# Second expert bias moved from TensorE's products to an add on VectorE, in a routed two-layer graph kernel

## The chip, the cores and the metric

The kernel runs on one core of a Trainium2 chip. The metric is the device time of one execution in microseconds (us). A core has TensorE (PE in the rows; its weight loads are PEld), VectorE (DVE), ScalarE (ACT), GpSimd (POOL) and SyncE (SP), which here only issues transfers. SBUF is the on-chip memory, PSUM the eight banks (128 partitions x 512 numbers of 32 bits) into which TensorE writes.

## The reference, cut to what matters

```python
# layer 0 and layer 1 are each a graph convolution and a feed-forward part; 64 graphs of 256 nodes, 256 features
x = x + gnn0(layernorm(x), adj, ...)
x = x + ffn0(layernorm(x), ...)           # shared MLP and 4 gated experts
x = x + gnn1(layernorm(x), adj, ...)      # the last convolution
x = x + ffn1(layernorm(x), ...)           # 8 experts, of which each token takes 2:

def _moe(tokens, router_w, w1, b1, w2, b2):
    probs = softmax(tokens @ router_w.T)
    rw, re = top_k(probs, 2)
    rw = rw / rw.sum(-1)
    combine = zeros((N, 8)).at[arange(N)[:, None], re].set(rw)
    out = tokens
    for e in range(8):
        h = gelu(tokens @ w1[e] + b1[e])
        y = h @ w2[e] + b2[e]             # b2: the bias that the change is about, (8, 256)
        out = out + combine[:, e:e + 1] * y
    return out
```

## The kernel before, in words

**Products in three parts.** Every 32-bit product is made of three TensorE products (the function mm3, lines 1385 to 1387): each operand is split into a high part, written by ScalarE, and a low part, which VectorE makes as the value less the high part. So names end in h and l: w1h and w1l are the weights of the eight experts, gTh and gTl a tile's turned rows, hTh and hTl its turned hidden values.

**First stage.** 32 pairs of graphs run through a pipeline of 36 steps (over_steps; each engine has its own function step). In one step pair k is in its first convolution (A), pair k-1 in the first feed-forward part (B), pair k-2 in the second convolution (C_; its results are the jobs M1g0 and M1g1, one PSUM bank each), pair k-3 in the last layer norm (D_, "3") and pair k-4 in the routing (E_). ScalarE scales M1g0 and M1g1 in place (conv_out, line 547), VectorE adds them to x (residual, line 781), GpSimd makes the root of the variance (power), and later sends the normed rows of a pair to two tables in main memory (routed), one for each token's first expert and one for its second: eight indirect transfers for a pair (send, lines 1319 and 1324). In step 33 (STEPS - 3) SyncE loads the eight experts' weights, ScalarE makes the high half of w2 (weights_high, line 591: two instructions that wait for these loads), in step 34 VectorE makes its low half (weights_low, line 1015). After the last step VectorE computes, from the counts of rows for each expert, the table of tiles (make_table), with the experts of eight tiles packed into one number (packs_i); it also folds the layer norm's shift into w1 and splits it.

**Second stage.** 272 tiles of 128 rows, of one expert each, in 136 units of two tiles (UT); units 0 to 67 belong to each token's first expert (r is 0), units 68 to 135 to the second (r is 1). Each engine runs over the units in over_units, a hardware loop whose body holds 16 units, so that t counts turns and u is 0 to 15. A unit u goes through:

- SyncE loads its rows (line 499), eight buffers ahead; TensorE turns them (rows_turned, line 1609, out<-cst,g); ScalarE writes gTh (line 708), VectorE gTl (1223)
- TensorE's first product (first_product), 12 instructions into bank 2 or 3; ScalarE's gelu (line 713, hf)
- TensorE turns it (hidden_turned, line 1609, out<-cst,hf); ScalarE writes hTh (718), VectorE hTl (1229)
- TensorE's second product (second_product) into bank 6 or 7. Ahead of the 6 instructions of each tile stands one more (line 1628): ones_r times b2r, which writes the bias. b2r is a tile of 128 partitions, zero but for row 0 (the high parts of b2) and row 1 (the low parts)
- ScalarE weighs it (weighted, line 726 for r 0, 730 for r 1). For r 0 VectorE adds the token's own row (finish, line 1239), then GpSimd sends the two tiles' rows to the output (send_back, line 1354; for r 1 line 1357, adding to what is there)

In a turn of TensorE's unit(u) stand hidden_turned(u), first_product(u+1), rows_turned(u+2) and second_product(u). An engine works its instructions off in the order written, and each wait is on a semaphore counted by units. TensorE reads which experts its next four units have (pack_of, line 331, packs_i) between the two tiles of every fourth second product.

**What b2 needs before.** ScalarE's queue loads b2 (line 699); VectorE splits it (lines 975 and 977, in other_biases, at step 0); SyncE writes both parts to main memory (keep_biases, line 443) and waits for them there, ahead of its loads of step 1; in step 34 VectorE zeroes b2r (line 1115, 128 x 2048); after all rows of the first table have landed SyncE loads b2r's two rows (line 492), and TensorE waits for these ahead of its first unit.

Of the kernel before, what the change touches and what calls it, by code (L numbers as in the profile page):

```python
# [8 lines left out]
fp32 = mybir.dt.float32  # L9
# [3 lines left out]
ALU = mybir.AluOpType  # L13
# [81 lines left out]
def build(nc, a, out):  # L95

    routed = [nc.dram_tensor(f"routed{r}", (E1 * CAP + E1 * P, ROW), fp32, kind="Internal").ap() for r in range(2)]
    bias_parts = nc.dram_tensor("bias_parts", (2, E1, D), fp32, kind="Internal").ap()

    ctx = ExitStack()  # L100
    with ctx:
# [42 lines left out]
        mb_stage = keep("mb_stage", [E1, D], fp32, stage_stack)  # L144
        mb_hi = keep("mb_hi", [E1, D], f32r, stage_stack)
        mb_lo = keep("mb_lo", [E1, D], f32r, stage_stack)
# [59 lines left out]
        b2r = kc("b2r", [P, E1 * D], f32r)  # L206
# [25 lines left out]
        mb_kept = sem("mb_kept")  # L232
# [37 lines left out]
        dve_setup, act_steps, a_done, b_steps, mb_steps = (sem(n) for n in ("dve_setup", "act_steps", "a_done", "b_steps", "mb_steps"))  # L270
        b2_clear = sem("b2_clear")
# [130 lines left out]
        def _(sp):  # L402
# [36 lines left out]
            def keep_biases():  # L439

                sp.wait_ge(mb_steps, 1)
                for i, part in enumerate((mb_hi, mb_lo)):
                    sp.dma_start(bias_parts[i], part[:, :].bitcast(fp32)).then_inc(mb_kept, 16)

# [9 lines left out]

            def step(k):
                d, nxt = ago(k, 3), ago(k, -1)
                if k[1] == 0 and k[2] == STEPS - 3:
                    load_experts()
                if starts(k):
# [11 lines left out]
                if k[1] == 0 and k[2] == 0:  # L471
                    keep_biases()
# [16 lines left out]
            sp.wait_ge(mb_kept, 2 * 16)  # L489
            sp.wait_ge(b2_clear, 1)  # L490
            for i, row in enumerate((0, 1)):
                sp.dma_start(b2r[row:row + 1, :].bitcast(fp32), bias_parts[i].rearrange("(a e) n -> a (e n)", a=1)).then_inc(m_loaded, 16)
# [20 lines left out]
        def _(act):  # L513
# [79 lines left out]
            def step(k):  # L593
# [71 lines left out]
                if k[1] == 0 and k[2] == STEPS - 3:  # L665
                    weights_high(0)
                    weights_high(1)
                if last:
                    nc.scalar.activation(warm[:, :], minus_half[:, 0:1], ACT.Gelu)
                if A:  # L670
                    if k[1] == 0 and k[2] == 0:
                        act.wait_ge(w_ready, 7)
                        act.wait_ge(mb_kept, 2 * 16)
# [5 lines left out]
                if C_:  # L679
                    conv_out("M1", c, 1, dsc[slot(c)][:, 2, :])  # L680

# [17 lines left out]
            act.dma_start(mb_stage[:, :], a["b2"]).then_inc(bias_loaded, 16)  # L699
# [20 lines left out]
            def weighted(t, u, r):  # L720
                n, v, q = unit_of(t, u), u % V2, u % U
                act.wait_ge(out_full, n + 1)
# [28 lines left out]
        def _(dve):  # L751
# [218 lines left out]
            def other_biases():  # L970

                dve.wait_ge(bias_loaded, 16 * 10)
# [734 lines left out]
```

## Time and profile before

| | us |
|---|---|
| median of 3 runs | 1912.15 (1910.86 to 1916.37) |
| the profiled execution | 1920.5 |
| its span, first to last instruction | 1918.7 |
| PE busy in the span | 1796.4 (94%) |
| DVE busy | 1389.0 (72%) |
| ACT busy | 1219.4 (64%) |
| POOL busy | 1051.3 (55%) |
| mean granted clock of TensorE | 0.959 of full |

A time in a row is in us from the span's start, a mean in ns. Busy shares overlap; they tell how full an engine is, not what sets the end. "idle before <- X" is the time an engine stood still ahead of an instruction and what ended it; "issue" is idle time with no cause in the profile. The names in a row are out<-in without buffer numbers. Busy times of PE overlap in a pipeline, so the distance of two starts is what an instruction takes of the path. One slice of the page's line by slices is a fortieth of the span, 48 us.

### The profile page before, as it was taken

To read this page: it belongs to the slowest core of one execution; us is meant where nothing else is said; L and a number is where in the kernel's file an instruction comes from. 1 tells how busy PE (TensorE), PEld (TensorE's weight loads), DVE (VectorE), ACT (ScalarE), POOL (GpSimd) and SP (SyncE) were. 2 spreads that over 40 slices of the span, in tenths; PEclk is the share of its full clock that TensorE was granted. 3 is DMA by queue.
4 is the path that set the end of the run, shared out by engine and by line. 5 is a ranking of instruction groups with operands and counts; after the bars stand their busy time and mean duration, and the time that the engine had idled before them with its cause. 6 is when DMAs were issued, how large, how long until landed. Compare 5 with 4: busy or idle time off the path is not lost.

```text
span 1918.7 us, 43985 instructions
## 1 busy us (share of the span) xinstructions
PE 1796.4 (94%) x12967; PEld 1663.4 (87%) x12968; DVE 1389.0 (72%) x4252; ACT 1219.4 (64%) x2553; POOL 1051.3 (55%) x1344
## 2 busy tenths in 40 slices
PE   4699999999999999999999999975999999999997
PEld 3589899889889889898898999863999999999997
DVE  4688889898898888889988888768555555333332
ACT  3566777677777677767766777542565656555564
POOL 2432556555556565656555555535344444777777
PEclk8899999999999999999999999985999999999999
DMA  4301111211121122112111211033344434677775
GB/s 109 90 1 45 46 46 54 82 46 46 55 81 46 47 60 75 46 46 84 51 47 48 86 46 35 32 125 116 120 126 125 127 122 147 120 130 126 124 129 68
DMA packets 125283, 151.21 MB, mean 79 GB/s; under 512 B 17904, under 2 KB 112667, under 8 KB 125085
## 3 DMA queue, kind: packets, MB, share of 16 engines
q1 hardware_dynamic: 84902, 79.92, 15.7%
q0 software_dynamic: 38784, 67.82, 14.4%
q8 instruction: 96, 1.57, 0.3%
q10 hardware_dynamic: 1402, 1.08, 0.2%
q14 instruction: 99, 0.81, 0.2%
HBM read 76.69 MB, written 74.15 MB: 79 GB/s over the span
## 4 chain that ended last, share of the span: by engine, by line
PE 63%; DVE 17%; ACT 10%; issue 6%; POOL 3%; DMA 0%; ACTq 0%; SPq 0%; DVEq 0%; POOLq 0%
PE bank L1385 17%; PE bank L1387 16%; PE bank L1386 16%; PE bank L1609 6%; DVE st L798 3%; ACT xnA L555 3%; ACT xnB L555 2%; PE bank L1628 2%; DVE xlA L774 2%; ACT xhA L533 2%; PE bank L1397 1%; DVE hl L761 1%; ACT ATh L523 1%; DVE x L781 1%; PE bank L1516 1%
## 5 line engine op out<-in xcount | busy, mean ns | idle before, releaser
L1324 POOL DMA_INDIRECT routed<-pay,idx x248 | 253.6, 1023 | 87.4 <-issue 87.4
L1275 POOL TENSOR_TENSOR vp<-mv,ln_eps 128x4 f32<-128x4 f32 x128 | 25.7, 201 | 485.2 <-DVE mv L803 485.2
L1357 POOL DMA_INDIRECT out<-ysb,isel x136 | 211.7, 1557 | 68.3 <-issue 50.2
L1229 DVE TENSOR_TENSOR hTl<-bank,hTh 128x512 fp32r<-128x512 f32 x136 | 94.1, 692 | 200.3 <-ACT hTh L718 200.3
L1354 POOL DMA_INDIRECT out<-ysb,isel x136 | 134.0, 985 | 170.5 <-DVE ysb L1239 145.6
L718 ACT ACTIVATE hTh<-bank 128x512 fp32r<-128x512 f32 x136 | 81.3, 598 | 219.6 <-PE bank L1609 219.6
L1279 POOL TENSOR_TENSOR rs<-vp,minus_half 128x4 f32<-128x4 f32 (+1 forms) x128 | 171.1, 1337 | 17.7 <-DVE vp L813 10.2
L798 DVE BATCH_NORM_STATS2 st<-x 128x6 f32<-128x256 f32 x512 | 178.1, 409 | 2.5 <-DMA x<-in_x 2.4
L1385 PE MATMUL bank<-w1h,gTh 128*128 x544 | 166.4, 306 | 0.4
L1223 DVE SCALAR_TENSOR_TENSOR gTl<-bank,gTh 128x512 fp32r<-128x512 f32 x136 | 94.0, 691 | 99.0 <-ACT gTh L708 97.7
L1385 PE MATMUL bank<-xThB,w0h 128*128 128x512 f32 x384 | 161.2, 420 | 1.5 <-DVE hl L761 1.1
L1387 PE MATMUL bank<-w1h,gTl 128*128 x544 | 154.9, 285 | 0.0
L1386 PE MATMUL bank<-w1l,gTh 128*128 x544 | 154.7, 284 | 0.0
L1385 PE MATMUL bank<-w1h,hTh 128*128 x544 | 153.7, 283 | 0.0
L1386 PE MATMUL bank<-w1l,hTh 128*128 x544 | 153.7, 282 | 0.0
L1387 PE MATMUL bank<-w1h,hTl 128*128 x544 | 153.5, 282 | 0.0
L1387 PE MATMUL bank<-xThB,w0l 128*128 128x512 f32 x384 | 152.0, 396 | 0.0
L1386 PE MATMUL bank<-xTlB,w0h 128*128 128x512 f32 x384 | 151.8, 395 | 0.0
L761 DVE SCALAR_TENSOR_TENSOR hl<-bank,hh 128x512 fp32r<-128x512 f32 x192 | 128.8, 679 | 11.2 <-ACT hh L523 11.1
L523 ACT ACTIVATE hh<-bank 128x512 fp32r<-128x512 f32 x192 | 112.0, 597 | 36.8 <-PE bank L1387 36.7
L547 ACT ACTIVATE bank<-bank,dsc 128x256 f32<-128x256 f32 x256 | 100.4, 441 | 34.3 <-PE bank L1387 34.3
L1385 PE MATMUL bank<-ATh,xhA 128*128 128x256 f32 x256 | 87.1, 340 | 24.5 <-DVE xlA L774 17.0
(264 smaller groups left out, 6681.0 us busy)
## 6 DMA issues: line engine op xcount, KB each, us to landing
g<-routed SPq DMA_DIRECT2D x272, 130.5 KB, 2.4
adj<-in_adj SPq DMA_DIRECT2D x31, 512.0 KB, 5.6
x<-in_x SPq DMA_DIRECT2D x31, 512.0 KB
out<-ysb,isel POOLq DMA_INDIRECT x272, 3.6
routed<-cst SPq DMA_DIRECT2D x32, 130.5 KB, 5.1
routed<-pay,idx POOLq DMA_INDIRECT x256, 4.5
w1l<-in_w SPq DMA_DIRECT2D x16, 256.0 KB, 5.9
adj<-in_adj ACTq DMA_DIRECT2D x1, 512.0 KB, 5.1
```

Of the source, the lines that this page charges most:

```text
L523: nc.scalar.activation(dst, ps[BANK[job]][:, :], func).then_inc(hi_done[BANK[job]], 1)
L547: ins = nc.scalar.activation(half, half, ACT.Relu, scale=d[:, t:t + 1])
L761: ins = V.scalar_tensor_tensor(out=dst, in0=bank[:, :], scalar=0.0, in1=hi, op0=op, op1=ALU.subtract)
L798: ins = V.bn_stats(st[q][:, t, :], src[:, t, :])
L1279: G.tensor_tensor(rs[q][:, 0:cols], vp[q][:, 0:cols], minus_half[:, 0:cols], ALU.pow).then_inc(pow_ready[q], 1)
L1324: G.indirect_dma_start(out=routed[i], out_offset=bass.IndirectOffsetOnAxis(ap=idx[s][:, i, t:t + 1], axis=0), in_=pay[s][:, t, :], in_offs ...
L1354: G.indirect_dma_start(out=out, out_offset=at, in_=ysb[q][:, i, :], in_offset=None, bounds_check=TOK - 1, oob_is_err=False).then_inc(retur ...
L1357: G.indirect_dma_start(out=out, out_offset=at, in_=ysb[q][:, i, :], in_offset=None, bounds_check=TOK - 1, oob_is_err=False, compute_op=ALU ...
L1385: mm(o, left[0], right[0], start=start, stop=False)
L1386: mm(o, left[0], right[1], start=False, stop=False)
L1387: return mm(o, left[1], right[0], start=False, stop=stop)
L1609: ins = turn(ps[bank][:, c0:c0 + P], src(i, k), ident)
```

## The change

b2 is no longer multiplied in. It is loaded once, the same 2048 numbers to each of the 128 partitions, into a tile b2_rows that lies where b2r lay; VectorE adds the right 256 of them to each tile's result in PSUM (add_bias), and ScalarE's weighted waits for that instead of for the product. VectorE now needs each tile's expert: it reads four packed numbers at the start of every 16 units. b2_rows is loaded by SyncE in step 34, once the last pair's M1g1 has been added to x. The split of b2, its way through main memory and the zeroing of b2r are gone. Besides, weights_high of step 33 is written behind that step's conv_out of M1g1, not ahead of its step's norm.

```diff
@@ -203,7 +199,7 @@
         HALF_W = E1 * KD * D
-        b2r = kc("b2r", [P, E1 * D], f32r)
+        b2_rows = kc("b2_rows", [P, E1 * D])
         U, UT, V2 = 8, 2, 2
@@ -436,12 +431,6 @@
-            def keep_biases():
-
-                sp.wait_ge(mb_steps, 1)
-                for i, part in enumerate((mb_hi, mb_lo)):
-                    sp.dma_start(bias_parts[i], part[:, :].bitcast(fp32)).then_inc(mb_kept, 16)
-
             def load_experts():
@@ -452,10 +441,18 @@
+            def load_second_bias():
+
+                last = (None, 0, PAIRS - 1)
+                sp.wait_ge(bank_free[BANK["M1g1"]], val(last, USES[BANK["M1g1"]], USE["M1g1"] + 1))
+                sp.dma_start(b2_rows[:, :], a["b2"].rearrange("(a e) n -> a (e n)", a=1).to_broadcast([P, E1 * D])).then_inc(m_loaded, 16)
+
             def step(k):
...
                     load_experts()
+                if k[1] == 0 and k[2] == STEPS - 2:
+                    load_second_bias()
                 if starts(k):
@@ -468,8 +465,6 @@
                     load(nxt)
-                if k[1] == 0 and k[2] == 0:
-                    keep_biases()
                 if k[1] == 0 and k[2] == 1:
@@ -486,10 +481,6 @@
             sp.sem_inc(a_done, 1)
-            sp.wait_ge(mb_kept, 2 * 16)
-            sp.wait_ge(b2_clear, 1)
-            for i, row in enumerate((0, 1)):
-                sp.dma_start(b2r[row:row + 1, :].bitcast(fp32), bias_parts[i].rearrange("(a e) n -> a (e n)", a=1)).then_inc(m_loaded, 16)
             sp.wait_ge(padded, (R + E1) * 16)
@@ -662,15 +653,11 @@
                         nc.scalar.activation(gh[:, i, :], ps[BANK[f"G{i}"]][:, :], ACT.Copy).then_inc(gh_ready, 1)
-                if k[1] == 0 and k[2] == STEPS - 3:
-                    weights_high(0)
-                    weights_high(1)
                 if last:
...
                         act.wait_ge(w_ready, 7)
-                        act.wait_ge(mb_kept, 2 * 16)
                     norm(a, "1", x[slot(a)], xnB)
@@ -678,6 +665,9 @@
                     conv_out("M1", c, 1, dsc[slot(c)][:, 2, :])
+                if k[1] == 0 and k[2] == STEPS - 3:
+                    weights_high(0)
+                    weights_high(1)
@@ -696,7 +686,6 @@
-            act.dma_start(mb_stage[:, :], a["b2"]).then_inc(bias_loaded, 16)
             degrees((None, 0, 0))
@@ -719,7 +708,7 @@
                 n, v, q = unit_of(t, u), u % V2, u % U
-                act.wait_ge(out_full, n + 1)
+                act.wait_ge(bias_added, n + 1)
                 for i in range(UT):
@@ -969,12 +958,10 @@
-                dve.wait_ge(bias_loaded, 16 * 10)
+                dve.wait_ge(bias_loaded, 16 * 9)
                 V.tensor_copy(brow[:, :], bstage[:, FOLDED:FOLDED + P]).then_inc(dve_setup, 1)
-                V.tensor_copy(ohi[:, :], ostage[:, :])
-                V.tensor_copy(mb_hi[:, :], mb_stage[:, :]).then_inc(dve_setup, 1)
+                V.tensor_copy(ohi[:, :], ostage[:, :]).then_inc(dve_setup, 1)
                 dve.wait_ge(dve_setup, 5)
-                V.tensor_tensor(mb_lo[:, :], mb_stage[:, :], mb_hi[:, :].bitcast(fp32), ALU.subtract).then_inc(mb_steps, 1)
                 V.tensor_copy(btmp[LOW_ROW:LOW_ROW + 1, :], brow[LOW_ROW:LOW_ROW + 1, :].bitcast(fp32)).then_inc(dve_setup, 1)
@@ -1112,7 +1099,6 @@
                     dve.wait_ge(rstd_ready["3"], PAIRS)
-                    V.memset(b2r[:, :].bitcast(fp32), 0.0).then_inc(b2_clear, 1)
                     weights_low(0)
@@ -1246,9 +1232,24 @@
+            PER = PACK // UT
+            pack = []
+
+            def add_bias(t, u):
+                v = u % V2
+                experts = [nc.vector.snap((pack[u // PER] >> (3 * (u % PER * UT + i))) & (E1 - 1)) for i in range(UT)]
+                dve.wait_ge(out_full, unit_of(t, u) + 1)
+                for i, e in enumerate(experts):
+                    half = ps[6 + v][:, i * D:(i + 1) * D]
+                    ins = V.tensor_tensor(half, half, b2_rows[:, bass.ds(e * D, D)], ALU.add)
+                ins.then_inc(bias_added, 1)
+
             def unit(t, u, r):
+                if u == 0:
+                    pack[:] = loaded(mybir.EngineType.DVE, packs_i, t * (LONG // PER), LONG // PER if not isinstance(t, int) or t < LAST else (UNITS - LAST * LONG) // PER, E1 ** PACK - 1)
                 if comes(t, u, 2):
                     rows_low(t, u, 2)
+                add_bias(t, u)
                 if comes(t, u, 1):
@@ -1257,6 +1258,8 @@
             hidden_low(0, 0, 0)
+            dve.wait_ge(table_ready, 2)
+            dve.wait_ge(m_loaded, 16)
             over_units(dve, unit)
@@ -1624,12 +1627,10 @@
                     o = ps[bank][:, i * D:(i + 1) * D]
-                    if w == 1:
-                        mm(o, ones_r[:, 0:P], b2r[:, bass.ds(e * D, D)], start=True, stop=False)
                     for k in range(KD):
...
                         c = bass.ds(e * (KD * D) + (w * E1 * KD + k) * D, D)
-                        ins = mm3(o, (h[:, cols], l[:, cols]), (w1h[:, c], w1l[:, c]), w == 0 and k == 0, k == KD - 1)
+                        ins = mm3(o, (h[:, cols], l[:, cols]), (w1h[:, c], w1l[:, c]), k == 0, k == KD - 1)
                 ins.then_inc(full, 1)
@@ -1675,7 +1676,6 @@
             pe.wait_ge(mw_ready, 4)
-            pe.wait_ge(m_loaded, 2 * 16)
             rows_turned(0, 0, 0)
```

Line numbers of the changed kernel differ from those before (VectorE's 1223, 1229, 1235 and 1239 are 1209, 1215, 1221 and 1225 in it, ScalarE's 547 and 591 are 538 and 582, TensorE's 1385 to 1387, 1609 and 1643 are 1388 to 1390, 1612 and 1644).

**VectorE in the second stage, one unit of r 0 (u is 1).** Before:

```order
L1223 SCALAR_TENSOR_TENSOR gTl<-bank,gTh 128x512 [waits gT_hi]
L1229 TENSOR_TENSOR hTl<-bank,hTh 128x512 [waits hT_hi]
L1235 CAST isel<-g 128x2 [waits returned1]
L1239 SCALAR_TENSOR_TENSOR ysb<-g,bank 128x256 [waits y_scaled]
L1239 SCALAR_TENSOR_TENSOR ysb<-g,bank 128x256
L1222 REGISTER_ALU [waits y_ready,sel_ready]
```

With the change:

```order
L1209 SCALAR_TENSOR_TENSOR gTl<-bank,gTh 128x512 [waits gT_hi]
L1244 REGISTER_ALU [waits out_full]
L1244 REGISTER_ALU
L1244 ISA
L1244 TENSOR_TENSOR bank<-bank,b_rows 128x256
L1244 REGISTER_ALU x2
L1244 ISA
L1244 TENSOR_TENSOR bank<-bank,b_rows 128x256
L1215 TENSOR_TENSOR hTl<-bank,hTh 128x512 [waits hT_hi]
L1221 CAST isel<-g 128x2 [waits returned1]
L1225 SCALAR_TENSOR_TENSOR ysb<-g,bank 128x256 [waits y_scaled]
L1225 SCALAR_TENSOR_TENSOR ysb<-g,bank 128x256
```

Two adds (b_rows is b2_rows), each behind three register instructions, have come between gTl and hTl, and the first of these register instructions holds the wait for the second product.

**TensorE in the second stage, the second product's first tile.** Before:

```order
L1609 MATMUL bank<-cst,g 128x128 x3
L1628 REGISTER_ALU [waits y_ready,hT_lo]
L1628 ISA
L1628 MATMUL bank<-b2r,ones_r 128x256
L1385 ISA
L1385 MATMUL bank<-w1h,hTh 128x256
L1386 REGISTER_ALU
```

With the change:

```order
L1612 MATMUL bank<-cst,g 128x128 x3
L1388 REGISTER_ALU [waits y_ready,hT_lo]
L1388 ISA
L1388 MATMUL bank<-w1h,hTh 128x256
L1389 REGISTER_ALU
```

The product with b2r is gone, and with it one register instruction; the same wait now stands ahead of the first product with w1h.

**ScalarE at the end of step 33.** Before:

```order
L582 ACTIVATE xT<-bank 128x512 x2
L547 ACTIVATE bank<-bank,dsc 128x256 x2
L591 ACTIVATE w1h<-w1l 128x2048 x2
L547 ACTIVATE bank<-bank,dsc 128x256 x2
L616 ACTIVATE ch_ex<-ch_key 128x64
```

With the change:

```order
L573 ACTIVATE xT<-bank 128x512 x2
L538 ACTIVATE bank<-bank,dsc 128x256 x4
L582 ACTIVATE w1h<-w1l 128x2048 x2
L607 ACTIVATE ch_ex<-ch_key 128x64
```

The two instructions on M1g1 have moved ahead of the two that make w2's high half.

## Rows read from the trace of the kernel before

**Rows 1.** The page: granted clock of TensorE in 40 slices, in tenths

```profile
PEclk8899999999999999999999999985999999999999
```

**Rows 2.** Groups by line: line engine op, out<-in xcount | busy, mean ns | idle before

```profile
L1628 PE MATMUL bank<-b2r,ones_r 128*128 x272 | 91.1, 335 | 10.3 <-issue 7.1 <-DVE hTl L1229 2.3
```

**Rows 3.** The lines 1354 and 1357: ns min/median/max, first and last start

```profile
L1354 POOL DMA_INDIRECT out<-ysb,isel x136: 982/985/997, 1352.4 to 1633.3; - x136
...
L1357 POOL DMA_INDIRECT out<-ysb,isel x136: 1554/1557/1588, 1636.6 to 1912.7; - x136
```

**Rows 4.** Timeline of PE, from 1800 and from 1896: start us, us, engine line op

```profile
1808.88 0.28 PE L1628 MATMUL bank<-b2r,ones_r 128*128 x1
1809.00 0.28 PE L1385 MATMUL bank<-w1h,hTh 128*128 x1
...
1896.34 0.60 PE L1609 MATMUL bank<-cst,hf 128*128 128x128 f32 x4
...
1900.32 0.60 PE L1609 MATMUL bank<-cst,hf 128*128 128x128 f32 x4
```

**Rows 5.** Timeline of all engines, 1500 to 1512

```profile
1499.99 0.99 ACT L726 ACTIVATE bank<-bank,g 128x256 f32<-128x256 f32 x2
...
1501.02 0.87 DVE L1239 SCALAR_TENSOR_TENSOR ysb<-g,bank 128x256 f32<-128x256 f32 x2
...
1502.26 0.69 DVE L1223 SCALAR_TENSOR_TENSOR gTl<-bank,gTh 128x512 fp32r<-128x512 f32 x1 [0.38 <-ACT gTh L708]
...
1502.72 0.28 PE L1387 MATMUL bank<-w1h,hTl 128*128 x1
...
1504.11 0.69 DVE L1229 TENSOR_TENSOR hTl<-bank,hTh 128x512 fp32r<-128x512 f32 x1 [1.16 <-ACT hTh L718]
...
1505.21 0.36 PE L1628 MATMUL bank<-b2r,ones_r 128*128 x1
```

**Rows 6.** Timeline of POOL in the second half

```profile
1642.29 1.56 POOL L1357 DMA_INDIRECT out<-ysb,isel  x1 [0.30 <-issue]
...
1804.21 1.56 POOL L1357 DMA_INDIRECT out<-ysb,isel  x1 [0.56 <-issue]
```

**Rows 7.** Line 331, reads of numbers into registers (PEldq: TensorE's sequencer)

```profile
L331 PEldq FUSED_REGOPS  x70: 46/151/156, 1340.0 to 1887.0; - x70
...
L331 PEldq TENSOR_LOAD <-packs_i x41: 297/315/752, 1355.4 to 1886.6; - x41
```

**Rows 8.** The chain that ended last, 1225 to 1350: start us, us, what

```profile
1285.50 3.62 ACT w1h L591 x2
...
1328.99 0.29 SPq L492
...
1337.06 1.13 PE bank L1609 x4
```

**Rows 9.** Timeline of PE between the stages

```profile
1285.73 0.28 PE L1387 MATMUL bank<-w0h,ZlY 128*128 128x256 f32 x1
...
1288.81 1.85 PE L1496 MATMUL bank<-rW,xT 128*128 128x8 f32 x16
```

**Rows 10.** Timeline of POOL, then of DVE, in the same stretch

```profile
1301.60 4.04 POOL L1324 DMA_INDIRECT routed<-pay,idx  x1 [0.30 <-issue]
...
1292.51 0.16 DVE L852 COPY ch_lg<-bank 128x32 f32<-128x32 f32 x1
...
1300.90 1.76 DVE L1115 MEMSET b2r<- 128x2048 f32 x1 [0.37 <-issue]
1302.59 4.42 DVE L1015 TENSOR_TENSOR w1l<-w1l,w1h 128x2048 fp32r<-128x2048 f32 x2
...
1329.88 4.48 DVE L1015 TENSOR_TENSOR w1l<-w1l,w1h 128x2048 fp32r<-128x2048 f32 x2
```

**Rows 11.** The chain that ended last, 0 to 75

```profile
8.19 0.35 ACTq L699
...
43.49 0.41 DVE mb_lo L977
```

More of the change, by code:

```diff
@@ L97, in build @@
     routed = [nc.dram_tensor(f"routed{r}", (E1 * CAP + E1 * P, ROW), fp32, kind="Internal").ap() for r in range(2)]
-    bias_parts = nc.dram_tensor("bias_parts", (2, E1, D), fp32, kind="Internal").ap()
     ctx = ExitStack()
@@ L143, in build @@
         otmp = keep("otmp", [16, D], fp32, stage_stack)
-        mb_stage = keep("mb_stage", [E1, D], fp32, stage_stack)
-        mb_hi = keep("mb_hi", [E1, D], f32r, stage_stack)
-        mb_lo = keep("mb_lo", [E1, D], f32r, stage_stack)
         stage_stack.close()
@@ L231, in build @@
         w_loaded, w_hi, w_ready = sem("w_loaded"), sem("w_hi"), sem("w_ready")
-        mb_kept = sem("mb_kept")
+        bias_added = sem("bias_added")
         bias_loaded, rows_in = sem("bias_loaded"), sem("bias_rows_in")
@@ L268, in build @@
         out_full, y_scaled, y_ready, sel_ready = sem("out_full"), sem("y_scaled"), sem("y_ready"), sem("sel_ready")
-        dve_setup, act_steps, a_done, b_steps, mb_steps = (sem(n) for n in ("dve_setup", "act_steps", "a_done", "b_steps", "mb_steps"))
-        b2_clear = sem("b2_clear")
+        dve_setup, act_steps, a_done, b_steps = (sem(n) for n in ("dve_setup", "act_steps", "a_done", "b_steps"))
         mask_turned, mask_loaded, held = sem("mask_turned"), sem("mask_loaded"), sem("held")
```

## The prediction

> **What bounds the kernel now.** I read the chain of waits first, then the second stage's unit in the timelines, then the stretch between the stages. From about 1347 to 1908 the kernel runs its 136 units, and TensorE's clock is at its full level there (2.4 GHz, a granted clock of 9 tenths or more in every slice from the twenty-ninth on) [rows 1]. There TensorE starts one instruction right behind another: the product with b2r at 1808.88 is followed 0.12 us later by the next [rows 4]. Its busy time of 91.1 us for 272 instructions with a mean of 335 ns [rows 2] is pipelined time; the path only gives 0.12 each. An undisturbed unit takes 1900.32 - 1896.34 = 3.98 [rows 4]. The average is longer, since TensorE itself stops for its reads of packed numbers: the sends of the first half run from 1352.4 to 1633.3, 67 units of 4.17, those of the second from 1636.6 to 1912.7, 67 units of 4.09 [rows 3] (a last send stands 1.3 and 1.9 behind its unit's first). VectorE and ScalarE wait for TensorE in every unit, and TensorE hardly ever for them (2.3 us in all ahead of line 1628, [rows 2]). Between the stages the chain is another: M1g1 of the last pair, its norm, GpSimd's 24 sends, the landing, SyncE's loads [rows 8].
>
> **The products removed.** 272 products with b2r go, at 0.12 each [rows 4]: **-32.6**. I assume that the first product behind the turns inherits the slower start (0.36 at 1505.21, [rows 5]) of the one with b2r, so that nothing more is won there.
>
> **The adds, and what covers them.** Two VectorE instructions of 128x256 come into each unit. Nearest is ysb's pair, also 256 wide with one PSUM operand, 0.87 for two [rows 5]. In the unit shown the second product ends at T = 1502.72 + 0.28 = 1503.00. The adds need three register instructions first (0.046 each for one operation, [rows 7]), so they run from about T+0.25 to T+1.12. hTl, next on VectorE, started at T+1.11 anyway, since it waits for ScalarE, and hTh ended just before; so weighted, next on ScalarE, hardly starts later. hTl ends at 1504.80 and TensorE wants it at 1505.21: 0.41 of slack [rows 5]. Queued behind the add's wait are hTl, and behind that ysb and the next gTl; TensorE waits for the first and the last. Cost in the average unit: nothing, as long as the round closes in time. The round in the first half is gTl 0.69, adds 0.87, a handoff of 0.04, and from weighted to the next gTl 1502.26 - 1499.99 = 2.27 [rows 5]: 3.87, against a new mean unit of 4.17 - 0.24 = 3.93. That is nearly even. I take +1.0 for jitter. Lower bound nothing; upper bound in the first rival.
>
> **The packed numbers.** Once in 16 units VectorE reads four: one read at 0.315 and four conversions of 0.151 make 0.92 (at most 0.752 + 4 x 0.156 = 1.38) [rows 7]. It stands ahead of gTl, and 0.41 is covered, so 0.5 shows, in 8 turns (the first is part of the start): **+4.1**. Bounds: nothing, if TensorE's own read at the same place covers it; 8 x 0.97 = 7.8. The Trainium skill (DMA: Bandwidth & Descriptors, Latency and other measured facts) gives a read into registers a floor of some 0.6 us; by it this term would be 8 x (0.6 + 0.6 - 0.41) = 6.3, while TensorE's reads here have a median of 0.315, and the sum goes by these.
>
> **Weights' high halves behind M1g1.** Before, ScalarE made w2's high halves from 1285.50 to 1289.12 and only then M1g1 [rows 8], though TensorE had ended M1g1 at 1285.73 + 0.28 = 1286.01 [rows 9]. Now M1g1 goes 3.0 earlier, and with it the sum, the norm and, behind it in GpSimd's order, the sends. The high halves come later, but VectorE wants them only at 1302.59. The routing gains less: VectorE's copy of the logits at 1292.51 can't start before TensorE's products end at 1288.81 + 1.85 = 1290.66 [rows 9, 10], so 1.8. That also moves VectorE's last split, which ends at 1329.88 + 4.48 = 1334.36 and frees TensorE [rows 10], to 1332.5. The rows of unit 1 (1337.06) land 3.0 earlier, and 0.6 more since SyncE no longer issues two transfers at 1328.99 [rows 8]: 1333.5. TensorE's first turn takes 1.13 from 1332.5 on, so the second begins at 1333.7: **-3.3**. The zeroing of 1.76 [rows 10] goes too, but behind it TensorE's logits are what is late, so it adds nothing. Bounds: 1.8, if the split stays last, and 4.5.
>
> **b2_rows.** 1 MB over SyncE's queue, where only weight loads stand ahead and nothing behind until the counts; it has from about 1287 to the first add, 60 us. Nothing.
>
> **The start.** ScalarE's queue issues one transfer less, 0.35, ahead of its first work, and VectorE loses the split of b2, 0.41 and a cast ahead of it of about 0.25: both are on the chain [rows 11]. **-1.0**. SyncE's wait for that split goes; its loads of step 1 were not late.
>
> **The end.** The last unit has nothing to hide the adds: weighted starts about 1.1 later. **+1.0** (0 to 2.5).
>
> Sum: -32.6 - 3.3 - 1.0 + 4.1 + 1.0 + 1.0 = **-30.8**. Against the profiled execution's own 1920.5 that is 1889.7. The median of the runs shown is 8.4 lower, as this execution was a long one; I carry the same difference over: 1912.15 - 30.8 = **1881**.
>
> **Rival 1: VectorE's round sets the first half.** Each add is a dynamic-address instruction behind three register ones. If these don't run while VectorE computes, and the adds don't overlap (0.48 each), the round is 0.69 + 2 x (0.48 + 0.14) + 0.04 + 2.27 = 4.24. At the middle, 4.05, the first half gains 0.12 in a unit, not 0.24: 8 us less, **1889**; at 4.24 21 less, **1902**. For it: the even count above. Against it: other pairs on VectorE do overlap, and it had idle time ahead of hTl in every unit. The sign to look for is TensorE waiting for hTl or gTl. Chance 0.25.
>
> **Rival 2: GpSimd sets the second half.** Most of its units there have 0.56 idle ahead of the first send, as at 1804.21, which with 0.30 and two sends of 1.56 makes 3.98 [rows 6]. If that idle time belongs to GpSimd, only 0.11 of 0.24 is won in 68 units: 9 less, **1890**. Against it: behind 1638 it had a backlog and sent seven in a row with 0.30 ahead of each, as at 1642.29, 1.86 each, 3.73 for a unit [rows 6], while TensorE's new mean is 3.85. Chance 0.1.
>
> **Rival 3, slower: the adds hold GpSimd's sends.** Between the stages one send took 4.04 where the steady ones take 0.99 [rows 3, 10] while VectorE zeroed b2r and then subtracted inside SBUF. If the adds do that too, GpSimd needs 3.73 + 0.87 = 4.60 for a unit of the second half where 4.09 was the mean: +35 there, and the other terms give back about 15: **1932**. It decides from a hold of 0.36 in a unit. Against it: in the first half sends run beside VectorE's instructions that read SBUF and PSUM, and 136 of them lie between 982 and 997 ns [rows 3]. The Trainium skill (SBUF — State Buffer, SBUF: two separate sides) says that a VectorE instruction with two SBUF inputs, or in a two-port mode, locks out GpSimd for its whole length; an add with one PSUM operand is neither. By that rule, the steady sends agree, and the stretched one beside the subtraction does too. Chance 0.04.
>
> **Chances and range.** The forecast has 0.58, the rivals 0.25, 0.1 and 0.04, and 0.03 is left for mixtures, such as rivals 1 and 2 at their worst. Down, with no cost for reads, jitter and end and the stretch between the stages at its upper bound, 38.1: 1874; I take 1873. Up, rival 1 reaches to 1902 and rival 2 to 1890; I take 1899. A measurement of this kernel tells about 0.3% (6 us) from no change. Faster by more than that 0.92, within it 0.03 (rival 1 at its worst with more), slower 0.05 (rival 3 and a round beyond 4.3).
>
> **What would show it.** Right: no product with b2r, undisturbed units of 3.74 in both halves, 3.9 on average; TensorE without waits for hTl but at the first unit of a turn; adds of 0.87 for two that begin some 0.25 behind the second product; sends still 0.99 and 1.56; M1g1 scaled right behind TensorE; w1h behind it; the second turn of rows some 4 us earlier. Wrong: waits on hTl or gTl in most units of the first half (rival 1), GpSimd back to back through the second with VectorE ready long before (rival 2), sends above 1 or 1.6 beside the adds (rival 3). The forecast fails if the second half gains much less than the first, or if the start of stage two has not moved.

## The result, and the profile after

Over 20 runs of each on one chip the changed kernel takes 1904.36 us (1898.11 to 1911.38) where the kernel before takes 1916.21 (1909.88 to 1922.49): a ratio of 0.9934, 95% interval 0.9923 to 0.9946. It is faster by 12.6 us (10.3 to 14.8); the forecast was 31. The profiled execution took 1904.97, its span is 1902.8, its mean granted clock 0.959 as before.

The groups by line (columns as in [rows 2]; the first is of the kernel before, the others of the changed one; then two lines by themselves, columns as in [rows 3]):

```profile
L1385 PE MATMUL bank<-w1h,gTh 128*128 x544 | 166.4, 306 | 0.4
...
L1388 PE MATMUL bank<-w1h,gTh 128*128 x544 | 167.3, 308 | 13.6 <-DVE gTl L1209 12.0
L1388 PE MATMUL bank<-w1h,hTh 128*128 x544 | 169.4, 311 | 4.6 <-DVE hTl L1215 3.1
L1244 DVE TENSOR_TENSOR bank<-bank,b_rows 128x256 f32<-128x256 f32 x272 | 104.3, 428 | 48.8 <-PE bank L1390 46.6
...
L1357 POOL DMA_INDIRECT out<-ysb,isel x136: 982/984/997, 1345.0 to 1625.2; - x136
...
L1360 POOL DMA_INDIRECT out<-ysb,isel x136: 1554/1557/1588, 1628.7 to 1896.9; - x136
```

TensorE now stands idle for gTl for 12.0 us in all, where it was idle for 0.4 ahead of the same products before; hTl, which the first rival names beside it, has 3.1, little more than the 2.3 before [rows 2]. GpSimd's sends last what they lasted [rows 3].

I cut the second stage into its units by the starts of the hf turns, the four instructions with which TensorE turns a unit's hidden values (out<-cst,hf); a turn start is the unit in which VectorE's loop begins its next 16 units. From the first hf turn to the last (135 units) it took 1904.19 - 1341.77 = 562.42 before and takes 1887.76 - 1335.21 = 552.55 now: 9.9 less, where 27.5 of the forecast's 30.8 were to be won. The second stage also starts 6.6 earlier (1341.77 - 1335.21), more than the 4.3 of the forecast; not all of that is the change's, as shown below. All kernels by this measure, each from its one profiled execution, with the lengths of the eight turn starts (of kernels without reads on VectorE, the units at the same places):

| kernel | 135 units | turn starts |
|---|---|---|
| before | 562.4 | 4.35, 4.38, 4.33, 4.02, 4.01, 3.98, 3.97, 3.98 |
| changed | 552.6 | 7.47, 5.98, 7.47, 5.44, 4.62, 5.22, 5.23, 4.39 |
| e1 spread reads | 540.0 | 4.31, 4.37, 4.32, 3.97, 3.92, 3.87, 3.91, 3.89 |
| e2 fixed row | 538.5 | 4.36, 4.37, 4.29, 3.99, 3.87, 3.88, 3.88, 3.90 |
| e3 no adds | 537.9 | 4.30, 4.39, 4.33, 4.08, 3.92, 3.87, 3.91, 3.90 |
| e4 reads alone | 572.3 | 5.96, 5.94, 5.93, 5.52, 4.93, 5.02, 4.97, 4.41 |
| e5 high alone | 561.6 | 4.36, 4.35, 4.34, 4.02, 4.01, 3.98, 3.97, 3.98 |
| e6 rows first | 537.0 | 5.63, 5.49, 5.55, 5.17, 4.34, 4.88, 4.81, 3.93 |
| e7 swap | 549.8 | 6.03, 7.47, 5.93, 5.31, 4.62, 5.29, 5.27, 4.42 |
| e8 spread, swap | 537.0 | 4.31, 4.36, 4.32, 3.93, 3.86, 3.83, 3.84, 3.87 |
| e9 spread, rows first | 526.6 | 4.01, 3.94, 3.95, 3.75, 3.75, 3.75, 3.74, 3.74 |
| e10 before, rows first | 559.3 | 3.97, 3.98, 3.98, 3.97, 3.98, 3.98, 3.97, 3.97 |
| e11 four behind gTl | 543.5 | 4.85, 4.78, 4.83, 4.20, 4.35, 4.36, 4.36, 4.04 |
| e12 reads twice | 574.8 | 10.3, 8.97, 8.94, 8.35, 6.10, 8.11, 8.29, 5.44 |

The first turn start, in the timeline of the kernel before (start us, us, engine line op):

```profile
1415.24 0.69 DVE L1223 SCALAR_TENSOR_TENSOR gTl<-bank,gTh 128x512 fp32r<-128x512 f32 x1 [0.68 <-ACT gTh L708]
...
1415.59 0.60 PE L1609 MATMUL bank<-cst,hf 128*128 128x128 f32 x4
...
1416.30 0.38 PE L1385 MATMUL bank<-w1h,gTh 128*128 x1
```

The first product stands 0.71 behind the hf turns there, not 0.35 as elsewhere, and 0.37 behind gTl's end (1415.93): TensorE waited for gTl in this unit already, which its idle time hardly shows, since its busy times overlap.

The same unit in the changed kernel, the first of the long ones:

```profile
1404.33 0.59 ACT L697 ACTIVATE gTh<-bank 128x512 fp32r<-128x512 f32 x1
1405.51 0.60 PE L1612 MATMUL bank<-cst,hf 128*128 128x128 f32 x4
...
1407.02 0.69 DVE L1209 SCALAR_TENSOR_TENSOR gTl<-bank,gTh 128x512 fp32r<-128x512 f32 x1 [2.31 <-issue]
1407.63 0.76 DVE L1244 TENSOR_TENSOR bank<-bank,b_rows 128x256 f32<-128x256 f32 x2
1408.05 0.38 PE L1388 MATMUL bank<-w1h,gTh 128*128 x1 [1.94 <-DVE gTl L1209]
...
1409.09 0.28 PE L1390 MATMUL bank<-w1h,gTl 128*128 x1
1409.21 0.28 PE L1388 MATMUL bank<-w1h,gTh 128*128 x1
...
1410.67 0.41 PE L1389 MATMUL bank<-w1l,hTh 128*128 x1
1410.88 0.41 PE L1390 MATMUL bank<-w1h,hTl 128*128 x1
```

Then line 326, VectorE's sequencer, which works on registers (ns min/median/max, first and last start), and two pieces of the chain that ended last (start us, us, what):

```profile
L326 DVEq FUSED_REGOPS  x34: 183/190/206, 1339.5 to 1863.7; - x34
L326 DVEq SEQ_ASSERT  x34: 23/23/41, 1339.7 to 1863.9; - x34
L326 DVEq TENSOR_LOAD <-packs_i x9: 345/357/611, 1338.8 to 1862.9; - x9
```

```profile
1405.40 0.36 DVEq L326
...
1406.91 0.06 DVEq L1208
```

gTh is ready at 1404.92, yet gTl starts at 1407.02, and the idle time carries the name issue: VectorE is busy with registers. The four reads fill 1406.91 - 1405.40 = 1.51 of it: one load of all four numbers (0.36), four conversions of 0.19, each with its assertion of 0.02, and 0.03 to 0.04 between any two. TensorE then waits 1.94. Behind it products start 0.21 apart (1410.67 to 1410.88) that before it stood 0.12 apart (1409.09 to 1409.21). The windows show what that is (us, busy of PE, PEld, DVE, ACT and POOL, granted clock, share and rate of DMA):

```profile
1405.50:1409.60 4.10, 2.16 (x19) 1.93 (x17) 2.18 (x6) 1.59 (x3) 1.97 (x2) 0.99 0.42 129
1409.60:1413.00 3.40, 3.40 (x19) 3.40 (x18) 1.41 (x3) 1.20 (x2) 1.50 (x2) 0.51 0.04 9
1413.00:1417.00 4.00, 3.86 (x33) 3.66 (x32) 2.99 (x7) 2.60 (x5) 0.46 (x1) 1.00 0.36 125
```

For 3.4 us behind the wait the granted clock is 0.51, the lower level of 1.2 GHz. The unit of 5.98 us has the same stop (its first product 2.58 behind the hf turns, against 2.54) without that: the fall costs 7.47 - 5.98 = 1.5.

An ordinary round of the changed kernel, from one first product to the next, in its timeline:

```profile
1453.40 0.38 PE L1388 MATMUL bank<-w1h,gTh 128*128 x1 [0.17 <-issue]
...
1454.81 0.28 PE L1390 MATMUL bank<-w1h,gTl 128*128 x1
...
1455.13 0.60 ACT L702 ACTIVATE hf<-bank 128x512 f32<-128x512 f32 x1 [0.24 <-PE bank L1390]
...
1455.62 0.59 ACT L697 ACTIVATE gTh<-bank 128x512 fp32r<-128x512 f32 x1
...
1456.25 0.69 DVE L1209 SCALAR_TENSOR_TENSOR gTl<-bank,gTh 128x512 fp32r<-128x512 f32 x1 [0.45 <-ACT gTh L697]
...
1456.80 0.60 PE L1612 MATMUL bank<-cst,hf 128*128 128x128 f32 x4
...
1457.27 0.38 PE L1388 MATMUL bank<-w1h,gTh 128*128 x1
```

The first product is 0.47 behind the hf turns here, not 0.35. It starts 0.33 behind gTl's end (1456.94), which is the least that any unit behind the first has. In the kernel before it was 0.33 to 0.38 in most units of the first half, where gTl was just in time, and 0.45 in most of the second; it was longer in one unit of four, behind TensorE's own read, and in one more of each turn. The round, from row to row: first product with its way to ScalarE 1.73 (to 1455.13), hf and then gTh 1.08 (to 1456.21), 0.04, gTl 0.69, 0.33: 3.87. TensorE's own work is now 3.74 for a unit.

Between the stages, timeline of ACT, PE and DVE:

```profile
1282.22 0.81 ACT L538 ACTIVATE bank<-bank,dsc 128x256 f32<-128x256 f32 x2 [0.54 <-PE bank L1390]
1282.95 3.71 ACT L582 ACTIVATE w1h<-w1l 128x2048 fp32r<-128x2048 f32 x2
...
1284.98 1.85 PE L1499 MATMUL bank<-rW,xT 128*128 128x8 f32 x16
...
1324.33 4.49 DVE L1002 TENSOR_TENSOR w1l<-w1l,w1h 128x2048 fp32r<-128x2048 f32 x2
```

M1g1 is scaled right behind TensorE (1281.90 + 0.28 = 1282.18), w1h behind it. From the end of the logits' products (1284.98 + 1.85 = 1286.83) to the end of the last split (1324.33 + 4.49 = 1328.82) it takes 1328.82 - 1286.83 = 41.99, before 1334.36 - 1290.66 = 43.70 [rows 9, 10]; to the first hf turn 48.38, before 51.11.

### The profile page after: what moved, and what is told of

The parts are those of the page before. It is cut to its first block and busy times, and to the rows that moved or that the text cites. A ratio compares the mean times of both kernels' runs of the same rounds, so it can differ in the third digit from the quotient of the medians.

```text
span 1902.8 us, 44301 instructions
## 1 busy us (share of the span) xinstructions
PE 1774.7 (93%) x12695; PEld 1632.3 (86%) x12696; DVE 1491.9 (78%) x4522; ACT 1232.3 (65%) x2553; POOL 1047.7 (55%) x1344
## 5 line engine op out<-in xcount | busy, mean ns | idle before, releaser
L1360 POOL DMA_INDIRECT out<-ysb,isel x136 | 211.7, 1557 | 60.6 <-issue 52.4
L1282 POOL TENSOR_TENSOR rs<-vp,minus_half 128x4 f32<-128x4 f32 (+1 forms) x128 | 170.8, 1334 | 17.9 <-DVE vp L802 10.4
L1388 PE MATMUL bank<-w1h,hTh 128*128 x544 | 169.4, 311 | 4.6 <-DVE hTl L1215 3.1
L1244 DVE TENSOR_TENSOR bank<-bank,b_rows 128x256 f32<-128x256 f32 x272 | 104.3, 428 | 48.8 <-PE bank L1390 46.6
L1388 PEld LDWEIGHTS bank<-w1h,gTh 128*128 128x128 f32 x544 | 103.4, 190 | 27.6 <-issue 19.9
```

Source lines behind the costliest of these rows:

```text
L1244: ins = V.tensor_tensor(half, half, b2_rows[:, bass.ds(e * D, D)], ALU.add)
L1282: G.tensor_tensor(rs[q][:, 0:cols], vp[q][:, 0:cols], minus_half[:, 0:cols], ALU.pow).then_inc(pow_ready[q], 1)
L1360: G.indirect_dma_start(out=out, out_offset=at, in_=ysb[q][:, i, :], in_offset=None, bounds_check=TOK - 1, oob_is_err=False, compute_op=ALU ...
L1388: mm(o, left[0], right[0], start=start, stop=False)
```

## The experiments

Theory A: VectorE's four reads at each turn start hold gTl and with it TensorE, which costs up to 2 us there, and sometimes the clock as well. Theory B: the products with b2r were the cover of the round that leads from TensorE's first product through ScalarE's hf and gTh and VectorE's gTl to the next first product; without them TensorE waits for gTl in ordinary units too. The rival to both is the prediction's first: the adds fill VectorE's round. Ratios are to the kernel before on the same chip, with 95% intervals; "by the units" is the 135 units of the table, one execution each.

**e1_spread.** One packed number for four units:

```diff
-                if u == 0:
-                    pack[:] = loaded(...)      # four numbers
                 if comes(t, u, 2):
                     rows_low(t, u, 2)
+                if u == 0:
+                    read(0)
                 add_bias(t, u)
                 if comes(t, u, 1):
                     hidden_low(t, u, 1)
+                if u % PER == PER - 1 and u < LONG - 1 and comes(t, u, 1):
+                    read(u // PER + 1)
                 finish(t, u, r)
```

> The change, but VectorE reads one packed number for four units (as TensorE does): the first of a turn behind gTl, the others behind hTl, where it is idle until ScalarE has scaled. Theory A (the four reads ahead of gTl hold TensorE for 1.94 us at a turn's start, and its clock falls to half behind the wait: 14 us over an ordinary unit in the eight turn starts of the changed kernel, of which some 4 were there before): 10 less than the changed kernel, so 22 to 25 below the kernel before, and turn starts of 4.0 to 4.5 us. Rival (the reads cost the same wherever they stand, since VectorE's round is full): no gain, 12 to 13 below the kernel before. Ordinary units stay at 3.74 to 4.15 by both.

Measured: 0.9874 (0.9850 to 0.9899), 24 us below the kernel before. The turn starts are what they were before the change (3.9 to 4.4), and the other units as in the changed kernel. That is what A said.

**e2_fixed and e3_no_adds.** e2: `experts = [0] * UT`, a fixed address in the add, no reads. e3: as e2, and `add_bias(t, u)` gone, weighted waiting for out_full.

> The change without VectorE's reads of packed numbers and without its register arithmetic: the adds take expert 0's row at a fixed address (the expert's own bias is left out, expert 0's stands in). Theory A: as in the spread version or 1 to 3 us better, 23 to 27 below the kernel before, turn starts of 4.4 or less. Theory B (the eight products were the cover of ScalarE's round from the first product over hf, gTh and gTl to the next first product, 3.86 us in all) says that ordinary units stay at 3.9 on average and the first product 0.4 to 0.7 behind the hf turns. Rival C (the register work ahead of the adds is what makes the round long): ordinary units fall to 3.74, and the time to 35 below.

> The change without adds and reads (the second bias is left out of the output): TensorE's products gone and nothing in their place. Theory B: the adds are no part of ScalarE's round, so this is within 3 us of the version with fixed addresses, 24 to 29 below the kernel before, and the wait for gTl stays (0.1 to 0.3 in ordinary units). Rival 1 of the prediction (VectorE's round with the adds in it sets the unit): units of 3.74 and 35 or more below the kernel before, 8 to 12 better than with fixed adds.

Measured: 0.9855 (0.9830 to 0.9879) and 0.9875 (0.9853 to 0.9898). By their units the two don't differ (538.5, 537.9), and the ratios' intervals overlap: two adds in each unit cost nothing. e1, which has the register arithmetic of the adds and the spread reads besides, is 1.5 above e2, so these cost 1.5 at most. Rival 1 falls. With nothing at all in the products' place 24.5 of 32.6 us are won. In e3 the first product of three ordinary units in four is still 0.47 to 0.6 behind the hf turns, which is left to B.

**e4_reads_alone.** The kernel before with the four-number read at `u == 0` of VectorE's unit and nothing else.

> The kernel before, with only VectorE's read of four packed numbers added at the start of each turn of 16 units (the values are not used, the biases stay on TensorE). Theory A: the wait does not need the change: 9 to 14 us slower than the kernel before, with turn starts of 6 to 7.5 and a granted clock of half behind them in the first half. Rival (VectorE has the slack, or TensorE's own read covers it; the turn starts of the changed kernel are long since gTl is late anyway): less than 4 us slower.

Measured: 1.0054 (1.0037 to 1.0072), 10 us slower; the units say 9.9. The reads need no other part of the change to do their harm. The turn starts are 5.96 down to 4.41, shorter than expected, and the clock part was expected wrongly: all eight windows stay at 1.00, as the first.

```profile
1416.27:1422.23 5.96, 4.24 (x36) 4.00 (x35) 2.83 (x6) 2.56 (x5) 3.19 (x4) 1.00 0.29 89
```

**e5_high_alone.** The kernel before with `weights_high(0)` and `weights_high(1)` behind `conv_out("M1", ...)`.

> The kernel before, with only the high halves of w2 moved behind M1g1 of the last pair. Theory: of the 6.56 us by which the second stage began earlier in the changed kernel, this is the larger part, 3 to 5 us below the kernel before; the units do not change. Rival (the zeroing of b2r, 1.76 us, and the loads behind it are what is late next, and the earlier start came from their removal): 1 us or nothing.

Measured: 0.9989 (0.9971 to 1.0008), -2 us (-6 to +2); the time alone can't tell the theory from its rival, nor from nothing. The profile can, taken from the end of the logits' products: 41.90 to the split's end and 48.53 to the first hf turn, the changed kernel's 41.99 and 48.38. The move is all of the gain between the stages but 0.15 at most; the zeroing and SyncE's two loads are still there in e5 and cost next to nothing.

**e7_swap.** The change with ScalarE's order turned:

```diff
-                if comes(t, u, 1):
-                    gelu(t, u, 1)
                 if comes(t, u, 2):
                     rows_high(t, u, 2)
+                if comes(t, u, 1):
+                    gelu(t, u, 1)
```

> The change, with ScalarE making gTh of two units on ahead of hf of the next instead of behind it. Theory B (gTl is late because its gTh waits behind hf, and hf for the first product): gTl ends 0.15 or more earlier, the first product comes 0.36 behind the hf turns again, ordinary units 3.74 but for TensorE's own read (3.87 on average): 8 to 12 us below the changed kernel, 20 to 25 below the kernel before, the long turn starts still there. Rival: hf becomes what TensorE waits for, and nothing is won or 3 to 8 us are lost against the changed kernel.

Measured: 0.9912 (0.9890 to 0.9934), 4 us below the changed kernel by the ratios, 2.8 by the units, where 8 to 12 were expected. The swap does what it says and wins little. In its timeline:

```profile
1459.69 0.60 PE L1612 MATMUL bank<-cst,g 128*128 128x128 f32 x4
...
1460.32 0.60 ACT L697 ACTIVATE gTh<-bank 128x512 fp32r<-128x512 f32 x1 [0.43 <-PE bank L1612]
1460.82 0.59 ACT L702 ACTIVATE hf<-bank 128x512 f32<-128x512 f32 x1
1461.05 0.69 DVE L1209 SCALAR_TENSOR_TENSOR gTl<-bank,gTh 128x512 fp32r<-128x512 f32 x1 [0.26 <-ACT gTh L697]
...
1462.08 0.38 PE L1388 MATMUL bank<-w1h,gTh 128*128 x1
```

ScalarE now waits 0.43 for the turned rows, which TensorE makes only behind its first product. The round runs through them instead of through hf and is 3.83 long. My version of B, that ScalarE's order made gTl late, was wrong; it is TensorE's own order that starts the round so late.

**e8_spread_swap.** e1 and e7 together.

> Both: one packed number for four units on VectorE, and gTh ahead of hf on ScalarE. If theories A and B each name one cause, their gains add up: 20 below the changed kernel, 31 to 35 below the kernel before, the forecast's sum. If they are one cause (gTl late in either case), it is no better than the better one of the two, 20 to 25 below the kernel before.

Measured: 0.9853 (0.9832 to 0.9874), 28 us below the kernel before, between the two bands; 3.0 below e1 by the units. The gains do add up (12.6 for e1 and 2.8 for e7, 15.6 for both), but the second is small.

**e9_spread_rows.** e8, and in TensorE's unit:

```diff
+                if comes(t, u, 2):
+                    rows_turned(t, u, 2)
                 if comes(t, u, 1):
                     mine[0] = experts_in_pack(pack[0], u + 1)
                     first_product(t, u, 1, mine[0])
-                if comes(t, u, 2):
-                    rows_turned(t, u, 2)
```

> The spread reads, gTh ahead of hf, and TensorE turning the rows of two units on ahead of the first product instead of behind it. By theory B gTl is then ready some 1.4 us ahead of its use, so no wait for it is left anywhere, turn starts included; but hf has only the second product (1.44 us) as cover. If hf fits: 32 to 38 below the kernel before. If it does not, TensorE waits for hf in every unit, 0.1 to 0.3 each: 0 to 20 below it.

Measured: 0.9790 (0.9773 to 0.9808), 40 us below the kernel before, a little more than expected. Its groups and a unit in its timeline:

```profile
L1393 PE MATMUL bank<-w1h,gTh 128*128 x544 | 165.4, 304 | 0.8 <-DVE gTl L1209 0.8
```

```profile
1446.80 0.60 PE L1617 MATMUL bank<-cst,hf 128*128 128x128 f32 x4
...
1447.23 0.60 PE L1617 MATMUL bank<-cst,g 128*128 128x128 f32 x4
...
1447.59 0.36 PE L1393 MATMUL bank<-w1h,gTh 128*128 x1
...
1448.89 0.60 ACT L697 ACTIVATE gTh<-bank 128x512 fp32r<-128x512 f32 x1
...
1449.38 0.60 ACT L702 ACTIVATE hf<-bank 128x512 f32<-128x512 f32 x1
...
1450.14 0.69 DVE L1209 SCALAR_TENSOR_TENSOR gTl<-bank,gTh 128x512 fp32r<-128x512 f32 x1 [0.26 <-DVE ysb L1225]
...
1450.54 0.49 PE L1617 MATMUL bank<-cst,hf 128*128 128x128 f32 x3
```

The rows are turned at 1447.23, ahead of the first product at 1447.59; hf is ready at 1449.98, in time for 1450.54. Undisturbed units are 3.74 apart, in both halves.

**e6_rows_first.** The same order on both engines, TensorE's rows first and ScalarE's gTh first, with the four reads left as in the change.

> The change with its four reads at the turn's start as they are, but TensorE turning the rows of two units on ahead of the first product and ScalarE making gTh ahead of hf. Theory B: gTl is then ready about 1.4 us ahead of its use, so this alone takes away the waits in ordinary units (some 13 us in all) and covers most of the 1.94 us at a turn's start, where hTl is what is left late: turn starts of 4.4 to 5.2, no granted clock below 0.9, 30 to 37 below the kernel before. Rival: the four reads hold hTl for as long as they held gTl, turn starts stay at 5.3 to 7.5, and only 24 to 28 are won.

Measured: 0.9855 (0.9824 to 0.9886), 28 us below the kernel before, which is the rival's number; the turn starts (5.63 to 3.93) lie between the two. The ordinary units are at 3.74, as the theory said; the turn starts come down by 0.3 to 1.9, and in the two that come down most the clock no longer falls (it is at 1.00 in each). The lead of gTl is not the 1.4 that I had reckoned but 0.5 (in e9 it ends at 1450.83, and the first product starts at 1451.33): in the first half it is held behind ysb on VectorE. In the second half, which has no ysb, gTl of e9 ends 1.0 or more ahead in all units but the last.

**e10_before_rows.** The kernel before with that order on both engines and nothing else. (No run has TensorE's order without ScalarE's.)

> The kernel before with that same order alone (the products with b2r stay on TensorE). Theory B (with the 0.24 us of these products gTl came just in time, and it is their removal that made it late): undisturbed units stay at 3.98, and only turn starts and units with TensorE's read can gain a little; 0 to 5 us below the kernel before. Rival (the new order is worth 13 us by itself, whatever the products do, and says nothing on why the change won so little): 10 to 16 below.

Measured: 0.9989 (0.9970 to 1.0008). Undisturbed units stay at 3.97. By the units the order is worth 13.4 behind the change (e1 to e9; 10.4 of it is TensorE's part, e8 to e9) and 3.2 ahead of it, of which 1.2 are in the turn starts (4.35 to 3.97 in the first) and 1.0 in the units right behind them. That is B's test: the lateness of gTl in ordinary units came with the removal. And from e10 to e9, with this order in both and the change's reads spread, the units give 559.3 - 526.6 = 32.7: once the round is off TensorE's path the removed products are worth all of their 32.6.

**e11_four_behind.** The change with the four reads between `rows_low` and `add_bias`.

> The change, with VectorE's four reads at a turn's start behind gTl and ahead of the adds, not ahead of gTl. The reads then run while VectorE waited 0.4 to 0.5 us for the second product, and hold the adds and hTl instead, which has some 0.4 more slack. Theory A (what counts is 2 us of registers ahead of something that TensorE wants next): turn starts of 4.9 to 5.6, the clock stays up, 3 to 8 us below the changed kernel, 16 to 21 below the kernel before. Rival (only the place ahead of gTl hurts): turn starts of 4.4, as with the spread reads, 24 below.

Measured: 0.9870 (0.9844 to 0.9896), 12 us below the changed kernel by the ratios, 9.1 by the units, which is more than theory A said; the time is the rival's. The turn starts are between the two: 4.8 in the first half (5.98 or more in the changed kernel, 4.3 to 4.4 in e1), 4.0 to 4.4 in the second. Most of the cost is the place ahead of gTl (9.1); four reads at once, behind gTl, still cost 3.5 more than the spread ones (e1). The adds of the first turn start begin 1.82 behind the hf turns there, with hTl behind them.

**e12_reads_twice.** The change with a second, unused read of the same four ahead of the first.

> The change, with the four reads at each turn's start made twice (the first four are not used). Theory A with the cost of the reads at 2 us: each of the eight turn starts is 2 us longer and the granted clock falls to half behind most of them (1.5 more where it stood full before): 18 to 28 us slower than the changed kernel, so 5 to 15 slower than the kernel before. If the registers cost less than the trace puts down to them (0.92, the prediction's estimate) and the rest of the turn start has another cause, a second four add 7 to 8, and it stays 4 to 6 below the kernel before.

Measured: 1.0033 (1.0012 to 1.0053), 19 us above the changed kernel by the ratios, 22 by the units. TensorE stands still for 3.57 in the first turn start where it stood for 1.94, 1.63 more, and 1.51 is what the sequencer's rows gave for four reads; the windows of its first two turn starts:

```profile
1412.28:1422.58 10.30, 6.73 (x34) 6.50 (x33) 3.59 (x8) 2.78 (x5) 3.94 (x4) 0.67 0.29 88
1482.48:1491.45 8.97, 5.55 (x34) 5.31 (x33) 3.59 (x8) 2.79 (x5) 3.47 (x4) 0.81 0.23 62
```

Six of eight now have a clock below 0.9.

## Why the prediction was wrong, step by step

**The packed numbers (+4.1): mis-sized threefold.** Taking the reads away gives 14.0 us (e2), spreading them 12.6 (e1), adding them to the kernel before costs 9.9 (e4). Two things were off. The duration: I took TensorE's conversions at 0.151 and its load at 0.315 [rows 7]; VectorE's are 0.190 and 0.357, each conversion is followed by an assertion, and with the time between them the four take 1.5 to 1.6 together (1.51 in the changed kernel, 1.63 in e12), not 0.92. The slack: the 0.41 was hTl's, at the second product. gTl, ahead of which the reads stand, had next to none: at the turn starts of the kernel before it ended 0.33 to 0.37 ahead of the first product in the first four and 0.45 to 0.49 in the others, where 0.33 is the least, and in the first three TensorE already waited for it. The bound of 7.8 did not hold either, and no term was there for the clock: 1.5 in each of two turn starts. On the Trainium skill's rule, a read into registers of some 0.6 us at least (DMA: Bandwidth & Descriptors, Latency and other measured facts): this case's loads have medians of 0.357 on VectorE and 0.308 on TensorE, so the rule was too high, while its sum of 6.3 was nearer than mine, for another reason.

**The products removed (-32.6): the cover went with them.** With no adds and no reads 24.5 are won (e3). The step that failed is this term: 0.24 was taken off every unit as path time, on the ground that TensorE hardly ever waits for the others, and no limit from another engine was set against it. The assumption written beside it did hold: the product that now stands behind the turns has their slower start (0.36 at 1403.99, where the b2r product had it). The 0.24 of a unit were the last of the time in which hf, gTh and gTl are made. The round through them is 3.87 (3.87 and 3.88 are the commonest lengths between 3.75 and 4.1 in the changed kernel, 29 units of 135): longer than the new 3.74, shorter than the old 3.98. I had worked out VectorE's round (3.87, set against a mean unit of 3.93; that it is the same number is chance) and not the one from TensorE through ScalarE and VectorE, though [rows 5] shows gTl of 0.69 that had waited 0.38 for gTh. e10 and e9 show it from both sides: e9 is 35.8 below the kernel before by the units, 3.2 of them the order's own and 32.7 the change's.

**The adds (0, jitter +1.0): right.** 0.76 for the pair where 0.87 was taken; 0.6 between e2 and e3 by the units. Rival 1 named the right sign, waits for gTl, but not the cause: no add is in the round. That its worst case, 1902, is close to the 1904 measured is luck.

**Weights' high halves (-3.3): right.** 2.7 in the two profiles, 1.7 of it at the split (1.8 was taken); e5 alone gives 2.6. The 0.6 for SyncE's two transfers is 0.15 at most (e5 still has them). Of the 6.6 by which stage two began earlier the other 3.8 lie ahead of the end of the logits' products, and within the scatter of the first stage from one execution to another: they ended between 1280.3 and 1293.6 in the profiles of the change and the experiments. So the start's -1.0 can't be told from nothing.

**The end (+1.0): half of it.** 0.5. From the last hf turn to the end of the span it is 1902.8 - 1887.76 = 15.04, before 1918.7 - 1904.19 = 14.51.

**Rivals 2 and 3: not there.** The sends take 984 and 1557 ns, unchanged, and the second half's units, 4.00 on average in the changed kernel, fall to 3.86 in e9 with the same GpSimd work. The stretched send of 4.04 [rows 10] was not the subtraction's alone: in the changed kernel, without the zeroing, the two sends that start beside that subtraction (1294.81 to 1299.29) take 1.97 and 1.90.

For the units the experiments give -24.5 with neither adds nor reads (e3), +0.6 for the adds (e2) and +14.0 for the reads and register work (the change), together -9.9. With -2.7 between the stages and +0.5 at the end it makes -12.1, and -12.6 was measured.

## What to carry to other kernels

Before you take work off the busiest engine, follow the round that leads from its product through the other engines back to it: what you remove was time in which they worked, and the slack to look at is that of the very operand in front of the next product, not that of its neighbour. Register work (loads, conversions) stands in an engine's order like an instruction: put it where that engine waits anyway, a little at a time, and take its price from the engine that will run it. Here the spread reads and the new order together (e9) brought another 28 us, over twice the 12.6 of the change alone.

## What the hardware showed that I had not expected

The granted clock may or may not fall to half behind a stop of TensorE of the same length. In the changed kernel the first three turn starts take 7.47, 5.98 and 7.47 us: with stops of 1.94, 1.98 and 1.93 the clock fell in the first and the third. In e7, with stops of 2.02, 1.93 and 1.93, it fell in the second alone. It fell in none of eight in e4 (1.72 the first) and e6 (1.62), and in six of eight in e12 (3.57 the first). What decides it is not settled here. A fall cost 1.5 us, about as much as the four reads.

The price of register work differs by engine and by how it is asked for. A conversion takes 0.190 on VectorE's sequencer and 0.151 on TensorE's [rows 7]. The load is the same on both when it brings one number (0.312 on VectorE in e1, below, 0.308 on TensorE in the changed kernel) and 0.357 when it brings four:

```profile
L326 DVEq TENSOR_LOAD <-packs_i x34: 301/312/565, 1339.9 to 1865.2; - x34
```
